# Expert routing: a slot table from TensorE products with one gather per expert, in place of 96 indirect scatters

## The chip, the cores and the metric

The kernel runs on one core of a Trainium2 chip. TensorE (PE in the profile) multiplies, and loads its stationary operand through PEld; VectorE is DVE, ScalarE is ACT, GpSimd is POOL, and SyncE (SP) issues transfers. [...] The metric is the device time of one launch in microseconds (us), the median of the runs.

## What is computed

A block with a GRU, two attentions and, at the end, a mixture of 64 experts beside a shared expert. The change touches the mixture alone (T = 2048 tokens of H = 512, E = 64 experts, K = 6 choices per token, at most CAP = 128 tokens per expert):

```python
scores = jax.nn.softmax(xf @ gate_w.T, axis=-1)
topk_w, topk_idx = jax.lax.top_k(scores, K)
flat_e = topk_idx.reshape(-1)
order = jnp.argsort(flat_e)
sorted_e, sorted_tok = flat_e[order], order // K
pos = jnp.arange(T * K) - offsets[sorted_e]          # a choice's place within its expert
buf_tok = jnp.full((E, CAP), T).at[sorted_e, pos].set(sorted_tok, mode='drop')
gx = xp[buf_tok]                                     # rows of the tokens; an empty slot has a zero row
g, u = jnp.split(jnp.einsum('ech,ehi->eci', gx, gate_up_proj), 2, axis=-1)
eo = jnp.einsum('eci,eih->ech', jax.nn.silu(g) * u, down_proj) * buf_w[..., None]
routed = jnp.zeros((T + 1, h)).at[buf_tok.reshape(-1)].add(eo.reshape(-1, h))[:T]
```

## The kernel before

The program is a row of stages. Each has its own semaphores, and between two stages all engines meet twice: at the end of the stage's block, and after POOL has cleared the semaphores (line 54 in the profile). The stages are the GRU (512 steps in order), the attention pairs, and then the three of this case.

**route_stage** (lines 1703 to 1997) works through B = 4 batches of 512 tokens, four tiles of 128 each. For a batch, PE forms y = the attention's output projection (`project`, line 1771), ACT copies it to `yb` (line 1865), PE transposes it (1781), ACT copies the transpose (1869), PE forms the gate's logits (`score`, 1792). DVE's `choose` then finds the six largest logits (1934, 1938), writes a one-hot `oh` of 24 choices x 64 experts per partition (1942), sums it to `mask` (1947), and PE counts with small bf16 products how many earlier tokens chose each expert (`place`, 1804 to 1807). DVE picks each choice's place from these counts (1960, 1964) and computes its slot number, expert x 128 + place (1966 to 1975); choices over capacity get an index past the end. POOL then scatters the whole token rows to a table `xg` in HBM, one indirect transfer for each of the 24 choices of a tile set, 96 in all (line 1898). A row carries 16 columns beside the 512: a number from which the expert stage finds where to store the result, and the token's six experts. ACT's exponentials of a batch (1873, 1874) give the weights. After the batches PE transposes the shared expert's weights (1827 to 1833, copied by ACT at 1880 to 1884), and the first batch's part of the shared expert follows (1840, 1889, 1994, 1854, 1997). POOL ends the stage by waiting for its scatters (1902).

**expert_stage** (2000 to 2216) goes through the 64 experts. PE's order for expert u is: transpose the token rows of u + 1 (2061), transpose the hidden rows of u - 1 (2081), gate and up product of u (2071), down product of u - 1 (2091). DVE copies the transposes (2171, 2177) and multiplies (2183). SP loads the gate and up weights four experts ahead (2031), ACT's queue the token rows (2034) and the down weights (2037). DVE's `destinations` (2189 to 2194) works out from the extra columns where each row of the result belongs; before it, DVE waits until an earlier store has landed, since the destination table holds four experts. POOL stores the results by an indirect transfer (2159) to `yk`, one row for each choice. ACT writes the result `eo` (2139) to two buffers in turn and waits for the store before the last.

**shared_and_combine_stage** loads `yk` and adds the six weighted rows of each token. In the GRU stage SP fills `xg` and `yk` with zeros beforehand (lines 247 to 254); a slot nobody wrote thus carries a zero row whose destination lies past the end.

Of the kernel before, what the change touches and what calls it, by code (L numbers as in the profile page):

```python
# [7 lines left out]
F32 = mybir.dt.float32  # L8
BF16 = mybir.dt.bfloat16
# [20 lines left out]
SLOTS = E * CAP  # L30
XW = D + 16
# [158 lines left out]
def gru_stage(nc, t, b_hh, next_weights):  # L190
# [8 lines left out]
    with ExitStack() as ctx:  # L199
# [16 lines left out]
        zeros = sb("zeros", [P, 1, XW])  # L216
# [25 lines left out]
        def _(sp):  # L242
# [3 lines left out]
            sp.wait_ge(zero_set, 2)  # L246
            R = 16
            xg = t.xg_dram.rearrange("(n r p) d -> n p r d", r=R, p=P)
            for n in range(SLOTS // (R * P)):
                sp.dma_start(xg[n], zeros[:].broadcast_to([P, R, XW])).then_inc(cleared, 16)  # L250
            yk = t.yk_dram.rearrange("(n r p) d -> n p r d", r=R, p=P)
            for n in range(CHOICES // (R * P)):
                sp.dma_start(yk[n], zeros[:, :, 0:D].broadcast_to([P, R, D])).then_inc(cleared, 16)
            sp.wait_ge(cleared, 16 * (SLOTS // (R * P) + CHOICES // (R * P)))

# [10 lines left out]
        def _(pool):  # L266
            nc.gpsimd.memset(zeros[:], 0.0).then_inc(zero_set, 1)
            pool.wait_ge(zero_set, 1)
            nc.gpsimd.memset(zeros[:, :, D], 1e6).then_inc(zero_set, 1)
# [1433 lines left out]
def route_stage(nc, t, su_w, sd_w, gate_up):  # L1703


    with ExitStack() as ctx:
        sem = ctx.enter_context(Sems(nc, "ro_"))

        def sb(name, shape, dt=F32):
# [6 lines left out]
        gwT, yb = sb("gwT", [P, KD, E]), sb("yb", [P, R, TT, XW])  # L1716
        above, base = sb("above", [P, 1]), sb("base", [P, B, TT])
        sil, hT = sb("sil", [P, 2, T]), sb("hT", [P, NC, T])
        lf, before, ones, carry = sb("lf", [P, P]), sb("before", [P, P], BF16), sb("ones", [P, P], BF16), sb("carry", [P, E], BF16)
        iota = sb("iota", [P, E])  # L1720
# [3 lines left out]
        pr, pk, valid, sf = sb("pr", [P, TT * K, E]), sb("pk", [P, TT * K]), sb("valid", [P, TT * K]), sb("sf", [P, TT * K])  # L1724
        slot = sb("slot", [P, B, TT * K], U32)
        py = ctx.enter_context(nc.psum_tensor("ro_py", [P, 2, 512], F32))
        pt = ctx.enter_context(nc.psum_tensor("ro_pt", [P, 2, 512], F32))
        pl = ctx.enter_context(nc.psum_tensor("ro_pl", [P, 512], F32))
        pp = ctx.enter_context(nc.psum_tensor("ro_pp", [P, 512], F32))
        pg = ctx.enter_context(nc.psum_tensor("ro_pg", [P, 2, 512], F32))  # L1730
        const_in, raw_in, wg_in = sem("const_in"), sem("raw_in"), sem("wg_in")
# [6 lines left out]
        pk_done, valid_done, product_done, kept_done, sf_done, noted, slots_ready, carried, tick = (sem(n) for n in (  # L1738
            "pk_done", "valid_done", "product_done", "kept_done", "sf_done", "noted", "slots_ready", "carried", "tick"))
        core_set, before_set, above_done, base_set, tail_set = (sem(n) for n in ("core_set", "before_set", "above_done", "base_set", "tail_set"))  # L1740
# [18 lines left out]
        def _(pe):  # L1759
# [84 lines left out]
            for c in range(NC):  # L1844
                if c >= 2:
                    pe.wait_ge(hidden_done, c - 1)
# [624 lines left out]
```

## Time and profile before

| | |
|---|---|
| three runs, median (lowest to highest) | 3966.25 us (3960.25 to 3973.56) |
| the profiled execution's time | 3962.8 us |
| its span, first to last instruction | 3961.1 us |
| busy share PE, DVE, ACT, POOL | 93%, 58%, 38%, 13% |
| mean granted TensorE clock | 0.974 |

The busy shares are means over stages with different limits; for this change the stretch from 3334 us (route_stage begins) to 3861 us (the combining stage begins) has to be read by itself. In a group of instructions the numbers after the bar are busy us, mean ns of one, and the idle time of its engine just before them with what ended it. In a timeline, the numbers are start, duration, engine, line, operation, out<-in, shape, count, and in brackets the idle time before.

### The profile page before, as it was taken

To read this page: it belongs to the slowest core of one execution; us is meant where nothing else is said; L and a number is where in the kernel's file an instruction comes from. 1 tells how busy PE (TensorE), PEld (TensorE's weight loads), DVE (VectorE), ACT (ScalarE), POOL (GpSimd) and SP (SyncE) were. 2 spreads that over 40 slices of the span, in tenths; PEclk is the share of its full clock that TensorE was granted. 3 is DMA by queue.
4 is the path that set the end of the run, shared out by engine and by line. 5 is a ranking of instruction groups with operands and counts; after the bars stand their busy time and mean duration, and the time that the engine had idled before them with its cause. 6 is when DMAs were issued, how large, how long until landed. Compare 5 with 4: busy or idle time off the path is not lost. (4 is left out here: it accounts for less than half of the span.)

```text
span 3961.1 us, 169151 instructions
## 1 busy us (share of the span) xinstructions
PE 3673.0 (93%) x68991; PEld 2358.3 (60%) x68991; DVE 2291.8 (58%) x6130; ACT 1502.0 (38%) x5279; POOL 525.1 (13%) x1107
## 2 busy tenths in 40 slices
PE   7999999999999999999799999868899998949989
PEld 3788888888888888887444444424333333525554
DVE  2566666666666666666577777734566664413338
ACT  0344444444444444444344444422444443201110
POOL 0111111101111111100122222200000000731110
PEclk9999999999999999999999999989999998979999
DMA  3910000000000000001111111020111121259977
GB/s 113 360 70 0 0 0 0 0 0 0 0 0 0 0 0 0 0 0 32 55 57 37 54 39 37 19 77 32 57 56 56 56 75 41 74 157 304 303 230 297
DMA packets 148323, 266.07 MB, mean 67 GB/s; under 512 B 23977, under 2 KB 77365, under 8 KB 144290
## 3 DMA queue, kind: packets, MB, share of 16 engines
q1 hardware_dynamic: 115874, 204.00, 14.9%
q10 hardware_dynamic: 18976, 43.01, 4.1%
q0 software_dynamic: 13408, 18.20, 1.3%
q8 instruction: 41, 0.67, 0.1%
q14 instruction: 24, 0.20, 0.0%
HBM read 148.41 MB, written 89.39 MB: 60 GB/s over the span
## 5 line engine op out<-in xcount | busy, mean ns | idle before, releaser
L318 PE MATMUL gru_prz<-ahead,h 128*4 128x160 f32 x16384 | 748.0, 300 | 9.8 <-DVE h L436 9.8
L318 PE MATMUL gru_pn<-ahead,h 128*32 128x128 f32 x16384 | 636.9, 273 | 0.0
L318 PEld LDWEIGHTS gru_pn<-ahead,h 128*32 128x32 f32 x16384 | 491.0, 110 | 35.2
L318 PEld LDWEIGHTS gru_prz<-ahead,h 128*4 128x4 f32 x16384 | 387.1, 87 | 147.4 <-DVE h L436 20.5
L417 DVE STREAM_TRANSPOSE gru_tr<-gru_prz 128x160 f32<-128x160 f32 x512 | 179.2, 350 | 467.7 <-PE gru_prz L318 467.7
L318 PE MATMUL gru_pz<-ahead,h 128*4 128x96 f32 x16384 | 433.3, 246 | 4.6 <-issue 4.6
L373 ACT ACTIVATE gru_rn<-gru_pre 128x16 f32<-128x16 f32 x512 | 119.7, 234 | 746.0 <-DVE gru_pre L420 746.0
L318 PEld LDWEIGHTS gru_pz<-ahead,h 128*4 128x4 f32 x16384 | 363.6, 87 | 6.7 <-issue 5.3
L279 POOL COPY gru_pick<-ident 128x4 f32 x512 | 96.5, 189 | 1374.1 <-PE gru_pz L311 1368.2
L950 DVE TENSOR_REDUCE da_mx<-da_ps 128x2 f32<-128x1024 f32 (+3 forms) x256 | 201.3, 817 | 130.8 <-PE da_ps L643 130.8
L436 DVE TENSOR_TENSOR_SCAN h<-gru_d 128x16 f32<-128x16 f32 (+1 forms) x1024 | 236.1, 231 | 51.9 <-ACT gru_d L380 0.9
L857 ACT ACTIVATE da_probT<-da_ps 128x1024 f32<-128x1024 f32 (+3 forms) x256 | 169.5, 702 | 193.7 <-PE da_ps L664 193.7
L341 PE MATMUL gru_pgi<-wide,gru_wst 128*128 x960 | 234.5, 326 | 3.9
L1898 POOL DMA_INDIRECT xg<-ro_yb,ro_slot x96 | 96.2, 1002 | 811.0 <-issue 810.7
L341 PEld LDWEIGHTS gru_pgi<-wide,gru_wst 128*128 128x128 f32 x960 | 143.1, 188 | 92.6 <-issue 92.6
L574 POOL TENSOR_SCALAR_AFFINE_SELECT da_probT<-da_probT 128x256 f32<-128x256 f32 x256 | 142.4, 567 | 417.6 <-ACT da_probT L857 417.6
L422 DVE STREAM_TRANSPOSE gru_tn<-gru_pn 128x128 f32<-128x128 f32 x512 | 162.6, 318 | 49.9 <-PE gru_pn L318 1.4
L311 PE MATMUL gru_pz<-gru_zin,gru_pick 128*4 128x96 f32 x4096 | 179.5, 247 | 0.0
L2071 PE MATMUL ex_pg<-ahead,ex_xT 128*128 128x384 f32 x512 | 177.9, 491 | 0.0
L367 ACT ACTIVATE gru_rn<-giT 128x16 f32 x512 | 120.2, 235 | 150.3 <-issue 147.4
L1634 DVE TENSOR_REDUCE fa_mx<-fa_ps 128x2 f32<-128x1024 f32 x128 | 150.6, 1218 | 44.6 <-PE fa_ps L1453 44.5
L376 ACT ACTIVATE gru_pn<-gru_bias_rows 128x128 f32<-128x128 f32 x512 | 144.2, 282 | 50.9 <-DVE gru_tn L422 1.4
(312 smaller groups left out, 5791.4 us busy)
## 6 DMA issues: line engine op xcount, KB each, us to landing
ahead<-in_L_ffn_gate_up_proj SPq DMA_DIRECT2D x64, 768.0 KB, 6.5
yk<-gru_zeros SPq DMA_DIRECT2D x6, 4096.0 KB, 35.5
ex_wd<-in_L_ffn_down_proj ACTq DMA_DIRECT2D x64, 384.0 KB, 5.7
ahead<-yk SPq DMA_DIRECT2D x16, 1536.0 KB, 9.2
xg<-gru_zeros SPq DMA_DIRECT2D x4, 4224.0 KB, 30.5
ex_xg<-xg ACTq DMA_DIRECT2D x64, 264.0 KB, 5.7
ahead<-wide SPq DMA_DIRECT2D x15, 1024.0 KB, 4.7
ahead<-xnT SPq DMA_DIRECT2D x15, 1024.0 KB, 4.5
```

What stands on the lines that cost most here:

```text
L311: last = nc.tensor.matmul(pz[32 * j:32 * j + B, par, 0:P - 32], pick[:, par, :], zin[:, j * P + 32:(j + 1) * P], start=True, stop=True)
L318: last = nc.tensor.matmul(rows(j), of(c), whh[:, c, j, cols], start=False, stop=True, skip_group_check=True)
L341: last = nc.tensor.matmul(pgi[:, 0:P], wst[:, k, :], xT[:, k, :, bass.ds(kb * 32 + 32, 32)], start=(k == 0), stop=(k == KD - 1))
L376: nc.scalar.activation(pn[:, 0:P], bias_rows[:], ACT.Copy).then_inc(seeded, 1)
L417: nc.vector.transpose(tr[:].rearrange("p c x -> p (c x)"), prz[:, RZ]).then_inc(tr_done, 1)
L422: nc.vector.transpose(tn[:], pn[:, 0:P]).then_inc(tn_done, 1)
L436: nc.vector.tensor_tensor_scan(t.h[:].rearrange("p c x -> p (c x)")[:, part.start * 32:part.stop * 32:2], d0[:, of, :].rearrange("p c o -> ...
L574: nc.gpsimd.affine_select(block_of, block_of, [[0, 2], [1, P]], ALU.is_ge, 0.0, base=0, channel_multiplier=-1).then_inc(kept, 1)
L857: nc.scalar.activation(probT[:, n % 2, 2 * part:2 * part + 2, n * P:T], ps[:, KBANK[2 * part]:KBANK[2 * part] + 2, n * P:T], ACT.Exp, scal ...
L950: nc.vector.tensor_reduce(mx[:, i, a, 2 * part:2 * part + 2], ps[:, bank:bank + 2, 0:(i + 1) * P], AX, ALU.max).then_inc(max_done, 1)
L1634: nc.vector.tensor_reduce(mx[:, i, 2 * half:2 * half + 2], ps[:, 2 * half:2 * half + 2, :], AX, ALU.max).then_inc(max_done, 1)
L2071: last = nc.tensor.matmul(pg[:, u % 2, 0:2 * I], xT[:, u % 2, k, :], wg[:, u, k, :], start=(k == 0), stop=(k == KD - 1))
```

## The change

Token rows are no longer scattered. SP stores the y of each batch once to a plain table `y` in HBM, row = token. To know which token sits in which slot, the kernel forms on TensorE, for every expert and place, the sum over choices of (one-hot of place) x (one-hot of expert x number): `at`, 24 choices x 128 places in bf16 (DVE), is the stationary operand, and `named` holds the one-hot of the expert times the partition number + 1 (ACT) and times 8 x tile + choice + 1 (POOL). 24 bf16 products of 128 x 128 per batch (`invert`) add up in one PSUM bank over all batches. At the end `table` on DVE splits the two sums into `row` (which token row slot p of expert e needs) and `dest` (the row of `yk` for the result; an empty slot reads row 0, and its destination lies past the end). The extra columns, the slot numbers, `valid` and `destinations` go. POOL gathers: the first four experts' rows at the end of route_stage, then one indirect gather for each expert, alternating with the stores. ACT's token loads go, and so does the zero fill of `xg` (4 transfers); the expert stage's POOL loop is written out.

The diff, cut to its core:

```diff
 # GRU stage, SP and POOL
-            for n in range(SLOTS // (R * P)):
-                sp.dma_start(xg[n], zeros[:].broadcast_to([P, R, XW])).then_inc(cleared, 16)
...
 # route_stage, SP
             sp.dma_start(suraw, su_w.rearrange("(c p) n -> p c n", p=P)).then_inc(raw_in, 16)
+            for b in range(B):
+                sp.wait_ge(y_copied, b * TT + TT)
+                sp.dma_start(y_rows[b], yb[:, b % R, :, :]).then_inc(y_stored[b], 16)
             for u in range(t.EU):
...
 # route_stage, PE
+            def invert(b):
+                pe.wait_ge(at_ready, b + 1)
+                pe.wait_ge(first_named, b + 1)
+                pe.wait_ge(second_named, b + 1)
+                for j in range(TT * K):
+                    last = nc.tensor.matmul(pi[:, 0:2 * E], at[:, j, :], named[:, j, :, :].rearrange("p n e -> p (n e)"),
+                                            start=(b == 0 and j == 0), stop=(b == B - 1 and j == TT * K - 1))
+                last.then_inc(inverted, 1)
...
             for b in range(1, B):
                 project(b, range(0, TT - 1))
                 place(b - 1)
                 project(b, range(TT - 1, TT))
                 transpose_y(b)
                 score(b)
+                invert(b - 1)
...
             for c in range(NC):
+                if c == 1:
+                    pe.wait_ge(lg_copied, B)
+                    pe.wait_ge(prod_done, B)
                 if c >= 2:
                     pe.wait_ge(hidden_done, c - 1)
                 gate_or_up(t.sgT, c, 0, gates)
                 gate_or_up(t.suT, c, 1, ups)
+                if c == 1:
+                    invert(B - 1)
...
 # route_stage, ACT (after the exponentials of a batch)
+                act.wait_ge(onehot, b + 1)
+                if b:
+                    act.wait_ge(inverted, b)
+                nc.scalar.activation(named[:, :, 0, :], oh[:], ACT.Copy, scale=nth1[:, 0:1]).then_inc(first_named, 1)
...
 # route_stage, POOL
             for b in range(B):
-                pool.wait_ge(slots_ready, b + 1)
-                pool.sem_inc(tick, 1)
-                for tt in range(TT):
-                    for k in range(K):
-                        nc.gpsimd.indirect_dma_start(
-                            out=t.xg_dram, out_offset=...slot[:, b, tt * K + k:tt * K + k + 1]...,
-                            in_=yb[:, b % R, tt, :], ...).then_inc(scattered[b], 16)
-            for b in range(B):
-                pool.wait_ge(scattered[b], ALL)
+                pool.wait_ge(onehot, b + 1)
+                if b:
+                    pool.wait_ge(inverted, b)
+                nc.gpsimd.tensor_tensor(named[:, :, 1, :], oh[:], which[:, b, :, :]..., ALU.mult).then_inc(second_named, 1)
+            for b in range(B):
+                pool.wait_ge(y_stored[b], 16)
+            pool.wait_ge(table_ready, 2)
+            for u in range(t.EU):
+                nc.gpsimd.indirect_dma_start(
+                    out=t.xg[:, u, :], in_=t.y_dram,
+                    in_offset=...t.row[:, u:u + 1]..., ...).then_inc(x_in, 16)
+            pool.wait_ge(x_in, 16 * t.EU)
...
 # route_stage, DVE, choose(b): the slot arithmetic (7 small operations) goes
+                if b:
+                    dve.wait_ge(inverted, b)
+                nc.vector.tensor_tensor(at[:], iota[:].unsqueeze(1).broadcast_to([P, TT * K, P]),
+                                        pk[:].unsqueeze(2).broadcast_to([P, TT * K, P]), ALU.is_equal).then_inc(at_ready, 1)
...
+            hidden(0)
+            hidden(1)
+            table()      # 10 operations: two on 64 x 15 elements, eight on 64
+            hidden(2)
...
 # expert_stage, ACT: load_tokens goes; POOL:
+            gather(U)
+            for e in range(1, E):
+                if e + U < E:
+                    gather(e + U)          # waits until the rows of expert e have been transposed
+                store(e - 1)               # waits for eo
+            store(E - 1)
...
 # expert_stage, DVE
-                        if not first or u == U - 1:
-                            v = (u + 1) % U
-                            dve.wait_ge(stored[v % 2], ...)
-                        destinations(q, u + 1)
...
```

## Rows read from the trace of the kernel before

**Rows 1.** Between routing and experts: length, busy PE/PEld/DVE/ACT/POOL, granted clock, DMA share, GB/s
```profile
3469.17:3510.59 41.42, 0.00 (x0) 0.00 (x0) 0.00 (x0) 0.00 (x0) 23.59 (x25) 0.53 0.09 27
```

**Rows 2.** The scatters: their group of instructions, and the last one in POOL's timeline
```profile
L1898 POOL DMA_INDIRECT xg<-ro_yb,ro_slot x96 | 96.2, 1002 | 811.0 <-issue 810.7 <-DVE ro_slot L1975 0.3
...
3499.10 0.98 POOL L1898 DMA_INDIRECT xg<-ro_yb,ro_slot  x1 [0.31 <-issue]
```

**Rows 3.** Timelines at the three stage ends, and SP's wait at line 54
```profile
3334.08 0.90 DVE L1908 TENSOR_TENSOR ahead<-ahead,ident 128x128 f32<-128x128 f32 x4 [0.91 <-PEq L54]
...
3510.59 0.06 DVE L2208 MEMSET ex_ecur<- 128x1 f32 x1 [41.42 <-PEq L54]
...
3851.99 0.98 POOL L2159 DMA_INDIRECT yk<-ex_eo,ex_dest  x1 [1.74 <-issue]
...
3861.01 5.18 PE L2278 MATMUL co_pa<-A,sgT 128*128 128x512 f32 x8 [10.50 <-PEq L54]
...
SPq L54 <- PEq L54: 0.7, 1, 0.7
```

**Rows 4.** Timelines of PE: bf16 counting products, what follows them, f32 transposes
```profile
3368.54 0.19 PE L1804 MATMUL ro_pp<-ro_carry,ro_ones 128*128 128x64 bf16 x1
...
3368.94 3.68 PE L1771 MATMUL ro_py<-ahead,A 128*128 128x512 f32 x8
...
3351.39 1.09 PE L1781 MATMUL ro_pt<-ident,ro_yb 128*128 128x128 f32 x8 [0.69 <-ACT ro_yb L1865]
```

**Rows 5.** DVE in the last batch: logits arrive, one-hot of 24 x 64
```profile
3424.55 0.42 DVE L1930 COPY ro_lg<-ro_pl 128x256 f32<-128x256 f32 x1 [4.98 <-PE ro_pl L1792]
...
3426.96 1.76 DVE L1942 TENSOR_TENSOR ro_oh<-ro_iota,ro_ef 128x1536 bf16<-128x1536 f32 x1
```

**Rows 6.** ACT: a 1024-wide pass, and the first copy of shared weights after the exponentials
```profile
L1574 ACT ACTIVATE fa_probT<-fa_ps 128x1024 f32<-128x1024 f32 x104 | 100.9, 1022 | 28.8 <-PE fa_ps L1476 28.8
...
3428.07 0.84 ACT L1880 ACTIVATE sgT<-ro_py 128x384 f32<-128x384 f32 x2
```

**Rows 7.** POOL: a product of two 512-wide operands
```profile
L567 POOL TENSOR_TENSOR da_rot<-da_qk,da_cs 128x512 f32<-128x512 f32 x32 | 40.6, 1268 | 101.7 <-ACT da_qk L800 101.7
```

**Rows 8.** PE: shared expert's first product, and its down products
```profile
3436.16 3.70 PE L1840 MATMUL ro_pg<-A,sgT 128*128 128x512 f32 x8 [0.28 <-ACT sdT L1884]
...
3457.88 10.57 PE L1854 MATMUL ro_py<-sdT,ro_hT 128*128 128x512 f32 x24 [0.85 <-DVE ro_hT L1994]
```

**Rows 9.** First experts: DVE's first copy, PE's transpose of the third expert's rows
```profile
3516.44 0.69 DVE L2171 COPY ex_xT<-ex_px 128x512 f32<-128x512 f32 x1 [5.79 <-DMA ex_kvec<-in_iota]
...
3523.14 0.63 PE L2061 MATMUL ex_px<-ident,ex_xg 128*128 128x128 f32 x4
```

**Rows 10.** PE, one step near the end, last transpose of rows; DVE's wait for stores
```profile
3833.13 0.64 PE L2061 MATMUL ex_px<-ident,ex_xg 128*128 128x128 f32 x4
...
3838.12 0.63 PE L2061 MATMUL ex_px<-ident,ex_xg 128*128 128x128 f32 x4
...
DVE ex_hit L2189 <- DMA yk<-ex_eo,ex_dest: 37.3, 41, 2.2
```

**Rows 11.** Transfers: three issue groups with median us to landing; one stretch (columns of Rows 1)
```profile
xg<-ro_yb,ro_slot POOLq DMA_INDIRECT x96, 2.3
...
ex_xg<-xg ACTq DMA_DIRECT2D x64, 264.0 KB, 5.7
...
yk<-ex_eo,ex_dest POOLq DMA_INDIRECT x64, 4.7
...
3730.00:3750.00 20.00, 20.00 (x73) 11.90 (x72) 7.79 (x28) 3.76 (x9) 3.91 (x4) 1.00 0.99 319
```

**Rows 12.** GRU steps (line 373, once per step) in and after the zero fill: ACT, clock, DMA share, GB/s
```profile
180.00:220.00 40.00, 2.81 (x12) 1.00 0.86 316
...
300.00:340.00 40.00, 2.57 (x11) 1.00 0.00 0
```

More of the change, by code:

```diff
@@ L2055, in transpose_x @@
                 v = u % U
-                pe.wait_ge(x_in[v], q * 16 + 16 * (u // U + 1))
+                if not first or u >= U:
+                    pe.wait_ge(x_in[v], q * 16 + 16 * (u // U))
                 if not first or u >= 2:
@@ L2115, in _, with step @@
             for u in range(U):
-                load_tokens(act, u, u)
                 load_down(act, u, u)
             nc.scalar.preload_act_table_set("silu_and_others")
-            def step(q, u, first, body=True, more=True, tokens=True):
-                if tokens:
-                    wait(act, xT_psum, q, u + 1)
-                    wait(act, dest_ready, q, u + 1)
-                    load_tokens(act, q * U + (u + U), u)
+            def step(q, u, first, body=True, more=True):
                 if body:
@@ L2145, in _, with gather, store @@
                     step(q, u, False)
-            step(NL - 1, 0, False, tokens=False)
+            step(NL - 1, 0, False)
             for u in range(1, U):
-                step(NL - 1, u, False, more=False, tokens=False)
-            step(NL, 0, False, body=False, more=False, tokens=False)
+                step(NL - 1, u, False, more=False)
+            step(NL, 0, False, body=False, more=False)
         @block.gpsimd
         def _(pool):
-            pool.dma_start(kvec[:], t.const["iota"][0:K].unsqueeze(0).broadcast_to([P, K])).then_inc(k_in, 16)
-            with pool.Fori(0, NL) as q:
-                for u in range(U):
-                    wait(pool, dest_ready, q, u + 1)
-                    wait(pool, eo_ready, q, u + 1)
-                    pool.sem_inc(tick, 1)
-                    nc.gpsimd.indirect_dma_start(
-                        out=t.yk_dram, out_offset=bass.IndirectOffsetOnAxis(ap=dest[:, u:u + 1], axis=0),
-                        in_=eo[:, u % 2, :], in_offset=None, bounds_check=CHOICES - 1, oob_is_err=False).then_inc(stored[u % 2], 16)
+            def gather(e):
+                pool.wait_ge(xT_psum, e - U + 1)
+                pool.sem_inc(tick, 1)
+                nc.gpsimd.indirect_dma_start(
+                    out=xg[:, e % U, :], out_offset=None, in_=t.y_dram, in_offset=bass.IndirectOffsetOnAxis(ap=t.row[:, e:e + 1], axis=0),
+                    bounds_check=B * T - 1, oob_is_err=False).then_inc(x_in[e % U], 16)
+            def store(e):
+                pool.wait_ge(eo_ready, e + 1)
+                pool.sem_inc(tick, 1)
+                nc.gpsimd.indirect_dma_start(
+                    out=t.yk_dram, out_offset=bass.IndirectOffsetOnAxis(ap=t.dest[:, e:e + 1], axis=0),
+                    in_=eo[:, e % 2, :], in_offset=None, bounds_check=CHOICES - 1, oob_is_err=False).then_inc(stored[e % 2], 16)
+            gather(U)
[4 more added lines that the diff above has]
+            store(E - 1)
             for s in range(2):
@@ L2393, in constants @@
         "before": (p[:, None] < p).astype(f),
[L2394 removed]
+        "iota": np.arange(P, dtype=f),
     }
```

152 lines of the change are left out of this document (76 added, 76 removed).

## The prediction, made before the changed kernel was run

> **What bounds the kernel now.** I read the busy times by stretch first, to find where no engine but one works. Between DVE's last addition in routing and DVE's first work for the experts lie 41.4 us in which PE, DVE and ACT do nothing and POOL alone is busy [rows 1]. The group of POOL's instructions says with what: 96 scatters of 1.00 us each, with 0.30 us between them [rows 2], so 125 us in a row; the last ends at 3500.08, 31 us after DVE is done at 3469.17 (3510.59 less the 41.42 of idle time in its row) [rows 2, 3]. So POOL sets the end of route_stage. Behind its last scatter another 10.5 us pass before any engine starts [rows 2, 3].
>
> Those 10.5 us need a closer look. A stage end without indirect transfers costs 0.9 us (DVE's row at 3334.08); the one behind the experts costs 8.0 us (POOL's last store ends at 3852.97, PE starts at 3861.01), and SP's wait at line 54 shows that only 0.7 us of such an end lie after the engines' first meeting [rows 3]. So the rest is POOL's own, before it arrives at that meeting. It is longer behind 96 indirect transfers than behind the 65 of the expert stage (64 stores and a small load): 2.5 us for 31 transfers, 0.08 us each, over a constant 2.8 us. I take it that POOL retires its transfers one by one at a stage end. Two points fix this line and don't test it.
>
> The expert stage I read from PE. One step runs from one transpose of rows to the next, 4.99 us near the end, and is PE back to back there [rows 10]; but the 61 steps from the third expert's transpose at 3523.14 to the last at 3838.12 take 315.0 us, 5.16 each [rows 9, 10]. DVE waits 41 times, 37.3 us in all, for an earlier store to land before it may work out the next destinations [rows 10]. This wait stands ahead of the copy of the hidden transposes that PE needs, so part of it reaches PE.
>
> **The change, part by part.** The sum is made on the profiled execution, 3962.8 us (span 3961.1 and 1.7 around it); the median of the runs is 3.4 us above it.
>
> *The zero fill of `xg` goes.* A GRU step takes as long beside the fill as after it (12 in 40 us in both stretches) [rows 12]: 0.
>
> *Routing, PE.* The 14 counting products of `place` follow each other in 0.40 us, 0.029 each for 64 columns [rows 4]. `invert` has 24 of 128 columns. Bounds: 24 x 0.029 = 0.7 us, and 3.3 us at the pace of the f32 transposes, 1.09 us for 8 [rows 4]. The nearest row is bf16 with half the columns: 24 x 0.058 = 1.4, and I take 1.5 with the start. Three of the four calls stand on PE's path: after the second and third batch's logits, and between the shared expert's second and third column block. The call after the last logits falls into ACT's delay, next.
>
> *Routing, ACT.* `named` of the last batch stands ahead of the copies of the shared weights, for which PE waits. It needs the one-hot, which ends at 3428.72 [rows 5]; its 1536 elements cost 1.5 us by the 1.02 us of a 1024-wide pass [rows 6] (bounds 1.0 and 2.0). With 3.0 us of `invert` before it the copies start at 3433.2 rather than at 3428.07 [rows 6]: 5.2 us later in all. In the earlier batches the pass ends before PE needs the y buffer, but only by some tenths in the first.
>
> *Routing, DVE and POOL.* `at` has 3072 elements, twice the one-hot's 1.76 us [rows 5], 3.5 us; about 1.3 us of slot arithmetic go. DVE idles 5.0 us before each batch's logits [rows 5], which hides the rest; without that cover each batch would cost 2.2 us. POOL's product of 1536 elements costs 3 x 1.27 = 3.8 us [rows 7]; PE asks for it over 10 us later.
>
> *Routing, the end.* The shared products start at 3436.16 + 5.2 = 3441.4; the three blocks take 21.7 us [rows 8]; `invert` of the last batch adds 1.5. DVE ends at 3469.17 + 5.2 + 1.5 = 3475.9. Meanwhile: two blocks end at 3455.9, `invert` at 3457.4; `table` costs at most 2 x 1.76 + 8 x 0.42 = 6.9 us [rows 5], I take 4; four gathers of 1.30 us [rows 2] are issued by 3466.6 and land 2.3 us after issue [rows 11]. That is 7 us before DVE ends, so POOL no longer decides, nor do its retirements (four of 0.08 us). The experts start at 3475.9 + 0.9 = 3476.8 instead of 3510.59: **33.8 us gained** (bounds: `invert` and `named` together 2.9 less to 5.9 more). PE's pause shrinks to some 2 us, so the granted clock, 0.53 on average in the old pause [rows 1], should stay full.
>
> *The first experts.* From the start, 3510.59, to the third expert's transpose PE needs 12.6 us now, as the rows come by transfer and DVE's first copy waits for a small load besides (5.79 us idle) [rows 9]. The rows now lie there. What is left ahead of that transpose, two sets of transposes, a copy and one product, is part of one 4.99 us step [rows 10]; I take 4.5. **8.0 us gained** (5 if the clock is low after all).
>
> *The steps.* `destinations` and its wait go; what is late next is PE itself: 4.99 us a step. 315.0 - 61 x 4.99 = 10.6; the first step stays longer, so **10 us gained** (bounds 0 and 10.6). A gather is issued three steps ahead, behind a store; behind it in POOL's order stands the next store. POOL's two issues cost 2.6 us of 4.99 [rows 2]. The landing, 2.3 us by the scatters and 5.7 by the old loads [rows 11], is hidden by 15 us.
>
> [...]
>
> *The end of the experts.* POOL now has 124 indirect transfers behind it, not 65: 59 x 0.08 = **4.7 us lost** [rows 2, 3] (bounds 0 and 4.7).
>
> *After that* nothing changes.
>
> Sum: 33.8 + 8.0 + 10.0 - 4.7 = 47.1; 3962.8 - 47.1 = 3915.7, as a median 3919.
>
> **The rivals.**
>
> (a) POOL's time at a stage end doesn't grow with its transfers, or has a limit below 124. For it: two points are no test. Then 3914.
>
> (b) The steps don't reach 4.99 because the transfers are the next bound. For it: the DMA engines are 0.99 busy [rows 11]. Against it: in that very stretch, at 319 GB/s, PE was busy for all 20 us [rows 11], and the bytes of a step fall slightly. Steps at the old 5.16: 3929. [...]
>
> (c) Slower: gathers and stores hold each other up in POOL's one queue. If it carried them one after another, a step could be no shorter than both: 2.3 (gather, by the scatters) + 4.7 (store) = 7.0 us [rows 11], and 61 x 2.0 = 122 us would be lost: 4041. It decides from 4.99 + 47.1/61 = 5.76 us a step. Against it: scatters issued 1.30 us apart land 2.3 us after issue [rows 2, 11], so the queue overlaps its transfers, and the stores have two steps until ACT needs the buffer.
>
> (d) The change doesn't free the tail, because the table is ready too late. It would have to take 11 us instead of 4 before it cost anything; each further us costs one. Not priced beyond that, as no row brings it there.
>
> **How the numbers follow.** A measurement here can tell about 0.3%, 12 us, from no change. Chances: my forecast 0.57, (a) 0.17, (b) 0.19, (c) 0.05, anything that eats nearly all of the gain 0.02. The gains' bounds added up give 28 to 56 us, so 3910 to 3938; the ends don't meet in one run, and (b) lies at 3929, so the range is 3909 to 3934. Faster 0.93, same 0.02, slower 0.05.
>
> **What would show it.** The experts' first instruction near 3477 us, with DVE's addition as the last work before it and POOL idle; `invert` near 1.5 us; DVE's first copy under 1 us after the stage's start; steps of 4.99 us throughout; some 12 to 13 us behind the last store. Wrong would be: PE waiting for gathered rows, ACT waiting for stores, steps above 5.1 us, or an `invert` near 3 us.

## The result, and the profile of the changed kernel

The changed kernel takes 3908.32 us (median of four runs, 3907.62 to 3911.95) against 3964.77 us before (four runs, 3960.25 to 3973.56): ratio 0.985, 95% interval 0.9837 to 0.9863, 56 us less. Forecast were 3919.0 us, 3909 to 3934. The direction and the place of the gain were right; the time lies 0.7 us below the range. On the profiled executions, 47.1 us were forecast, and 54.3 came (3962.8 to 3908.48; the spans fell from 3961.1 to 3906.8). Stage by stage, from the first instructions of each stage in both traces:

| stretch | before, us | changed, us | difference | forecast |
|---|---|---|---|---|
| start to routing | 3334.08 | 3335.91 | +1.8 | 0 |
| routing | 176.51 | 141.57 | -34.9 | -33.8 |
| experts' start to the third expert's copy | 13.39 | 5.03 | -8.4 | -8.0 |
| 61 steps | 314.81 | 304.90 | -9.9 | -10.0 |
| rest to the end of the last store | 14.18 | 14.18 | 0 | 0 |
| last store to the combining stage | 8.04 | 3.71 | **-4.3** | **+4.7** |
| combining | 100.04 | 101.48 | +1.4 | 0 |

One row is off, by 9.0 us: what lies behind the last store. The first and the last row are differences between executions: over fourteen traces, this case's kernels and variants, routing starts between 3333.9 and 3338.6 whether or not `xg` is filled with zeros, and the combining stage, which the change leaves alone, takes 100.0 to 101.5.

The end of routing and the start of the experts in the changed kernel's timeline (start, duration, engine, line, operation, out<-in, shape, count, in brackets the idle time before):

```profile
3455.87 1.50 PE L1817 MATMUL ro_pi<-ro_named,ro_at 128*128 128x128 bf16 x24
...
3466.05 1.00 POOL L1928 DMA_INDIRECT xg<-y,row  x1 [0.30 <-issue]
...
3475.68 0.69 DVE L2045 TENSOR_TENSOR wide<-wide,ro_py 128x512 f32<-128x512 f32 x1 [1.89 <-PE ro_py L1871]
...
3477.48 1.21 PE L2105 MATMUL ex_px<-ident,xg 128*128 128x128 f32 x8 [1.84 <-PEq L52]
3478.24 1.29 DVE L2221 COPY ex_xT<-ex_px 128x512 f32<-128x512 f32 x2 [1.88 <-PE ex_px L2105]
...
3481.67 0.63 PE L2105 MATMUL ex_px<-ident,xg 128*128 128x128 f32 x4
```

POOL's last gather is issued 9.6 us before DVE's last addition, and 1.1 us behind that addition the experts begin; compare [rows 1 to 3], where DVE is done 41.4 us early. DVE's first copy starts 0.8 us into the stage rather than 5.9 [rows 9].

The expert stage in one stretch, and its end (the windows' columns are those of [rows 1]):

```profile
3570.00:3670.00 100.00, 100.00 (x362) 59.70 (x361) 27.42 (x60) 18.55 (x40) 40.92 (x41) 1.00 1.01 314
```

```profile
3800.61 0.98 POOL L2202 DMA_INDIRECT yk<-ex_eo,dest  x1 [1.74 <-ACT ex_eo L2178]
...
3805.30 6.64 PE L2310 MATMUL co_pa<-A,sgT 128*128 128x512 f32 x8 [6.17 <-PEq L52]
```

PE is busy for the whole 100 us, and 59 of the 61 steps are 4.99 us (the first 5.41, the last 5.15; of before's, 23 were above 5.05). Behind the last store lie 3.7 us; in [rows 3] it was 8.0 from 3852.97 to 3861.01. The gathers cost what [rows 2] said, and their landing is slower than that of the loads they replaced (5.7, [rows 11]), hidden three steps ahead:

```profile
xg<-y,row POOLq DMA_INDIRECT x64, 7.9
yk<-ex_eo,dest POOLq DMA_INDIRECT x64, 5.9
```

### The profile page after: what moved, and what is told of

It reads as the page before. It is cut to its first block and busy times, and to the rows that moved or that the text cites. A ratio compares the mean times of both kernels' runs of the same rounds, so it can differ in the third digit from the quotient of the medians.

```text
span 3906.8 us, 168625 instructions
## 1 busy us (share of the span) xinstructions
PE 3668.3 (94%) x69056; PEld 2363.5 (60%) x69087; DVE 2267.9 (58%) x5855; ACT 1507.9 (39%) x5283; POOL 506.0 (13%) x1077
## 3 DMA queue, kind: packets, MB, share of 16 engines
q1 hardware_dynamic: 109874, 190.92, 14.5%
## 5 line engine op out<-in xcount | busy, mean ns | idle before, releaser
L420 DVE TENSOR_TENSOR_SCAN gru_narg<-gru_tn,gru_rn 128x64 f32<-128x64 f32 x512 | 149.4, 292 | 17.5
```

Source lines behind the costliest of these rows:

```text
L420: nc.vector.tensor_tensor_scan(narg[:].rearrange("p c o -> p (c o)"), tn[:, 0:KD * 32:2], rn[:].rearrange("p c o -> p (c o)"), 0.0, ALU.mu ...
```

## The experiments

The diffs are cut to the lines that make the experiment; what was expected stands word for word as it was put on record before the run.

### What POOL's time at a stage's end depends on

The trace also keeps POOL's DRAIN, the instruction with which it leaves a stage (it is not counted as busy). Before, it takes 7.89 us behind the scatters and 5.37 behind the experts; the prediction had put 7.7 and 5.2 us down to transfers there (96 and 65 of 0.08 us, above a constant 2.8). In the changed kernel it takes 0.38 us behind the four gathers of routing and 1.52 us behind the 124 transfers of the experts. The lines of the kernel before, then those of the changed one (ns least, median and most, then when it starts):

```profile
L1706 POOLq DRAIN  x1: 7892/7892/7892, 3501.6 to 3501.6; - x1
L2006 POOLq DRAIN  x1: 5368/5368/5368, 3854.3 to 3854.3; - x1
...
L1699 POOLq DRAIN  x1: 380/380/380, 3470.0 to 3470.0; - x1
L2054 POOLq DRAIN  x1: 1523/1523/1523, 3802.9 to 3802.9; - x1
```

In the changed kernel's expert stage one issue, the 114th, stands still on the way, 2.19 us where the gather before it waited 0.31:

```profile
3760.21 1.02 POOL L2195 DMA_INDIRECT xg<-y,row  x1 [0.31 <-issue]
3763.89 1.01 POOL L2202 DMA_INDIRECT yk<-ex_eo,dest  x1 [2.66 <-ACT ex_eo L2178]
3767.09 1.02 POOL L2195 DMA_INDIRECT xg<-y,row  x1 [2.19 <-issue]
```

**probe_counts** sets indirect transfers of its own into stages that have none.

```diff
 # filter stage (112), full attention (200), combining stage (48)
+        @block.gpsimd
+        def _(pool):
+            idle_transfers(nc, t, sem, pool, 112)
 # with t.far[:] = 1000000
+def idle_transfers(nc, t, sem, pool, n):
+    done = sem("probed")
+    for _ in range(n):
+        nc.gpsimd.indirect_dma_start(
+            out=t.nowhere, out_offset=bass.IndirectOffsetOnAxis(ap=t.far[:, 0:1], axis=0),
+            in_=t.ident[:], in_offset=None, bounds_check=P - 1, oob_is_err=False).then_inc(done, 16)
+    pool.wait_ge(done, 16 * n)
```

> The changed kernel, with indirect transfers added on POOL in three stages that have none: 112 in the filter stage, 200 in the full attention, 48 in the combining stage. All their rows are out of range, so they write nothing; the computation is whole. Read: how long POOL's drain at the end of each of these stages lasts. Theory A (every indirect transfer of a stage costs 0.081 us at its end; fitted on 96, 65 and 4 transfers): 9.2, 16.3 and 4.0 us. Theory B (POOL retires in passing once about 106 to 113 transfers lie open, so that only the rest is left for the end): 48 still costs 4.0, while 112 or 200 leave clearly less than 9.2 and 16.3, and one or more issues stand still for about 2 us on the way, as the one at the 114th transfer of the expert stage of the changed kernel did. Theory C (the short drain of 1.5 us behind 124 transfers comes from gathers and stores taking turns with waits, or from code that is not a loop, not from the count): 112 and 200 back to back cost 9.2 and 16.3.

Measured, in the filter stage, the full attention and the combining stage, 9.20, 7.15 and 3.97 us:

```profile
L1061 POOLq DRAIN  x1: 9195/9195/9195, 2754.2 to 2754.2; - x1
L1341 POOLq DRAIN  x1: 7153/7153/7153, 3088.9 to 3088.9; - x1
L2273 POOLq DRAIN  x1: 3968/3968/3968, 3887.6 to 3887.6; - x1
```

The rows out of range were not written: POOL's queue has 11520 packets more than in the changed kernel, 32 for each of the 360 transfers, but 0.20 MB more in all, where their rows (64 KB a transfer) would be 23.6 MB. The queue (packets, MB, share of 16 engines) in the changed kernel and here:

```profile
q0 software_dynamic: 10816, 27.33, 2.2%
...
q0 software_dynamic: 22336, 27.53, 2.4%
```

Counts of 48 and 112 cost 0.082 us each; 200 cost as much as 87, and 87 is 200 - 113. The 114th of them, in the full attention, stood still for 2.97 us, where the 111th to 113th came 0.30 us behind the one before:

```profile
2951.86 0.98 POOL L59 DMA_INDIRECT nowhere<-ident,far  x1 [0.30 <-issue]
2955.80 1.80 POOL L59 DMA_INDIRECT nowhere<-ident,far  x1 [2.97 <-issue]
```

Theory B holds, as far as the count of open transfers goes; A and C fall.

**fewer_gathers** stays below the limit in the changed kernel's own stage.

```diff
 # expert_stage, PE: no wait for rows that are not gathered
-                if not first or u >= U:
+                if v < 2 and (not first or u >= U):
                     pe.wait_ge(x_in[v], q * 16 + 16 * (u // U))
 # expert_stage, POOL
             def gather(e):
+                if e % U >= 2:
+                    return
                 pool.wait_ge(xT_psum, e - U + 1)
```

> The changed kernel without the gathers of every third and fourth expert (30 of 60 in the expert stage; those experts work on old rows, so part of the computation is left out): 94 indirect transfers in the expert stage instead of 124, with the same straight code and the same waits. Theory A: drain 7.7 us at the end of the stage, though the kernel with 124 showed 1.5, so A needs something else for that kernel. Theory B (a limit between 96 and 124 that 94 does not reach): 7.7 us, no issue that stands still, and the end comes about 6 us later than in the changed kernel although 30 gathers less are issued. Theory C (turns of gathers and stores, or code that is not a loop): about 1.2 us, and the time stays within 1 us of the changed kernel or below.

Measured: drain 7.73 us behind 94 transfers, no issue that stood still, 9.9 us behind the last store. One run took 3911.37 us. Fewer transfers, a longer end:

```profile
3798.58 0.98 POOL L2204 DMA_INDIRECT yk<-ex_eo,dest  x1 [1.74 <-ACT ex_eo L2178]
...
3809.49 1.19 PE L2312 MATMUL co_pa<-A,sgT 128*128 128x512 f32 x1 [12.40 <-PEq L52]
```

**idle_first** turns the limit to use in the kernel before.

```diff
 # route_stage, POOL, ahead of the first batch
+            idle_transfers(nc, t, sem, pool, 20)
```

> The kernel before with 20 indirect transfers more, at the start of routing, while POOL has nothing to do; all their rows are out of range, so they write nothing, and the computation is whole. Routing then has 116 indirect transfers instead of 96. Theory A (0.081 us each at the stage's end): drain 9.5 us instead of 7.9, the kernel 1.6 us slower. Theory B (at the 114th open transfer POOL retires those that have landed, in one go): the 94th scatter stands still for some 2 us, the drain at the end is 0.4 to 1 us, and the kernel is about 5 us faster although it does more (ratio 0.9988); the drain behind the experts stays at 5.4.

A miss: drain 7.89 us, the cost of 96, and no issue stood still (the 111th to 116th came 0.30 us behind the one before). The 20 transfers added 640 packets to POOL's queue, 14048 for 13408, and 0.01 MB, as in the three variants below; ratio to before 1.001 (0.9998 to 1.0023). Theory B in that form, "all that have landed", was wrong. Two variants asked why.

**idle_unawaited** and **idle_between** change the waiting and the place.

```diff
 # both: idle_transfers returns done and does not wait; at the end of the stage
+            pool.wait_ge(done, 320)
 # idle_between alone, in place of the call ahead of the first batch
             for b in range(B):
+                if b == 2:
+                    done = idle_transfers(nc, t, sem, pool, 20)
                 pool.wait_ge(slots_ready, b + 1)
```

> As idle_first (the kernel before with 20 indirect transfers that write nothing at the start of routing), but POOL awaits their landing only at the end of the stage, not right behind them. idle_first showed a drain of 7.9 us, as for 96, and no issue that stood still. H1 (POOL clears by itself what has landed when it then has nothing to do for some 10 us): 7.9 again. H2 (POOL's own wait for their landing, with issues behind it, is what clears them): 116 count, the 94th scatter stands still for about 2 us, drain 0.4 to 1 us. H3 (transfers of another target are not counted with the scatters): 7.9.

> The kernel before with the 20 transfers that write nothing between the second and the third batch's scatters, back to back with them and not awaited there. They delay the scatters behind them by 26 us, so the kernel is some 25 us slower by that alone; read are the drain and the issues. H1 and H2 of idle_unawaited: 116 count, an issue near the 114th stands still for about 2 us, and the drain falls to 0.4 to 1 us. H3 (another target, not counted): 7.9 us.

Measured: 7.89 us, and 7.57 us, the cost of 92 = 116 - 24; no issue stood still in either (0.30 us ahead of the 111th to 116th). H2 falls; H1 and H3 don't give 92. But 20 is the number of added transfers, with a semaphore of their own, and 24 the number of the first batch's scatters, with theirs. That gave a rule, an estimate of mine from these drains: when 113 lie open, POOL clears all up to the last transfer of the semaphore whose last one is oldest. In the changed kernel six semaphores take turns, and the oldest last one is the 106th.

**shared_semaphore** tests it: the order of idle_unawaited, other semaphores.

```diff
-        scattered = [sem(f"scattered{b}") for b in range(B)]
+        first, later = sem("scattered0"), sem("scattered1")
+        scattered = [first] + [later] * (B - 1)      # the 20 count on later
```

> As idle_unawaited (the kernel before with 20 indirect transfers that write nothing at the start of routing), but these 20 count on the same semaphore as the scatters of the second to fourth batch; the first batch keeps its own. Same 116 transfers in the same order. Rule S, formed on the drains so far: when 113 transfers lie open, POOL clears, ahead of the 114th, all up to the last one of that semaphore whose last transfer is the oldest (113 with one semaphore in probe_counts; 106 in the expert stage of the changed kernel with six in turn; 20 in idle_first; 24 in idle_between; 1 and then 106 in rows_on_pool). Here that is the first batch's last scatter, the 44th transfer: 72 remain, and the drain lasts 5.9 us. H1 of idle_unawaited (POOL clears in its idle time of 12 us behind the 20) and H3 (another target is not counted): 7.9 us as there. No limit at all (0.081 us each): 9.5 us.

Measured: 5.93 us. The stage behind begins 8.5 us after the last scatter, not 10.5:

```profile
3500.03 0.98 POOL L1909 DMA_INDIRECT xg<-ro_yb,ro_slot  x1 [0.30 <-issue]
...
3509.52 0.06 DVE L2219 MEMSET ex_ecur<- 128x1 f32 x1 [39.40 <-PEq L54]
```

The drains of the case against open at the end x 0.0817 + 0.05 us (the first five lines fix the two figures). What was cleared on the way follows, in the last seven lines, from the rule on the semaphores. That rule was formed on these drains; only the last line was forecast by it:

```
stage of kernel                  transfers  cleared on the way  open  by the rule  drain, us
changed kernel, routing              4            0               4      0.38        0.38
probe_counts, combining             48            0              48      3.97        3.97
fewer_gathers, experts              94            0              94      7.73        7.73
before, routing                     96            0              96      7.89        7.89
probe_counts, filter               112            0             112      9.20        9.20
before, experts                     65            0              65      5.36        5.37
probe_counts, attention            200          113              87      7.16        7.15
changed kernel, experts            124          106              18      1.52        1.52
late_gathers, experts              128          106              22      1.85        1.85
rows_on_pool, experts              129        1 + 106            22      1.85        1.85
idle_first, routing                116           20              96      7.89        7.89
idle_between, routing              116           24              92      7.57        7.57
shared_semaphore, routing          116           44              72      5.93        5.93
```

### What stretched the steps

**own_columns** does the part of the change that I had named as the cause, alone.

```diff
-        dest = sb("dest", [P, U], U32)
+        dest = sb("dest", [P, E], U32)
 # DVE, before destinations(q, u + 1)
-                            dve.wait_ge(stored[v % 2], ...)
```

> The kernel before, with one part of the change alone: the destinations of every expert get a column of their own (64 instead of 4), so DVE does not wait for an earlier store to land; rows are still scattered, loaded and the destinations still worked out. POOL's stores and DVE's rounds of the expert stage are written out instead of looped. My theory (the wait for stores is what stretches the steps): 61 steps of 4.99 to 5.00 us instead of 5.16, 10 us less, ratio 0.9975. Rival (transfers bound the steps, and the change gained by moving fewer bytes): steps stay at 5.16, ratio 1.000. At the end of the experts, 65 indirect transfers from code that is not a loop: theories A and B say a drain of 5.4 us as before, theory C (loop or not) about 1 us, so 4 us less again.

Ratio to before 1.0011 (1.0001 to 1.002): nothing gained, and the 61 steps took 321.7 us. They were 4.99 us in runs of up to 23, with nine of 6 to 8.6 us between them. The rows came too late; DMA groups (KB each, median us to landing), PE's waits for rows (us in all, times, the longest, which is the stage's start), and the first of the late ones:

```profile
ahead<-in_L_ffn_gate_up_proj SPq DMA_DIRECT2D x64, 768.0 KB, 9.7
ex_wd<-in_L_ffn_down_proj ACTq DMA_DIRECT2D x64, 384.0 KB, 9.6
ex_xg<-xg ACTq DMA_DIRECT2D x64, 264.0 KB, 10.4
...
PE ex_px L2061 <- DMA ex_xg<-xg: 61.5, 9, 46.1
```

```profile
3595.24 0.63 PE L2061 MATMUL ex_px<-ident,ex_xg 128*128 128x128 f32 x4
3602.40 0.74 PE L2061 MATMUL ex_px<-ident,ex_xg 128*128 128x128 f32 x4 [2.01 <-DMA ex_xg<-xg]
```

Around that wait the landing of ACT's loads had grown: of the down weights from 8.5 us (issued at 3570.6) to 15.4 (3590.6), of the rows from 12.5 (3576.3) to 15.9 (3586.3); SP's in the same stretch grew from 9.7 to 10.8 only. My reason falls: without the wait for stores, PE waits for the rows in ACT's queue, 15.4 us in 8 times beyond the stage's start. At the end of the stage the drain was 5.37 us behind 65 transfers, from code that is not a loop, so theory C falls here as well.

**light_weights** keeps the wait and moves fewer bytes.

```diff
-                    if more:
+                    if more and v % 2 == 0:
                         load_down(act, q * U + (v + U), v % U)
```

> The kernel before with fewer bytes to move and nothing else: the down weights of every second expert are loaded once and not again (192 KB less per step on average; those experts use another expert's down weights, so part of the computation is changed). The wait of DVE for stores stays. By the packets of the trace of before a step asks 5.06 us of all 16 DMA engines, the dropped loads 0.7 of them. Theory T (the steps of before were stretched by transfers near their limit; the wait for stores only passes it on, as stores land late): 4.3 us of transfers a step, stores land within about 3 us, DVE's wait for them falls from 37 us to under 10, steps of 4.99 us, 10 us less (ratio 0.9975). Theory W (the wait costs what it costs, whatever else is moved; my reason in the prediction): wait about 37 us, steps 5.16, ratio 1.000.

Ratio 0.9971 (0.9961 to 0.9981); 305.4 us for the 61 steps. DVE's wait for stores is 6.5 us in 9 times, against 37.3 in 41 [rows 10] (the first line below, what ended DVE's idle time ahead of its line 2189: us, times), and the stretch below it moves 277 GB/s with DMA engines 0.84 busy:

```profile
  DMA yk<-ex_eo,ex_dest: 6.5, 9
...
3570.00:3670.00 100.00, 99.92 (x360) 59.11 (x360) 37.84 (x140) 18.52 (x40) 19.62 (x20) 1.00 0.84 277
```

The stores landed 3.6 us after issue, not 4.7 [rows 11]. So the wait was late because transfers were: theory T over W. The wait itself is still there, and the steps come within 0.5 us of the changed kernel's 304.9. But T in the form "16 engines are full" did not survive the next run.

**more_bytes** loads the changed kernel's transfers.

```diff
 # SP, behind load_gate_up in each step
+                    sp.dma_start(t.spill[e], t.sdT[0:64, 0, :]).then_inc(spilled, 16)
```

> The changed kernel with one store more per step: 64 rows of 2 KB to memory that nobody reads, from SP behind its load of weights (60 of them). By the packets of the trace a step of the changed kernel asks 4.90 us of all 16 DMA engines where PE takes 4.99; the store adds 64 packets of about 0.13 us, 0.5 us over 16 engines. Theory T (transfers lie right behind PE, and the changed kernel's steps reach 4.99 because gathered rows move in larger packets): 5.4 us a step, about 25 us more. Theory W (transfers are far from their limit; only the wait for stores stretched the steps of before): steps stay at 4.99, within 2 us.

No step was longer: 304.6 us for 61, 3906.30 us in the one run, at 339 GB/s:

```profile
3570.00:3670.00 100.00, 100.00 (x362) 59.58 (x361) 27.45 (x60) 18.82 (x41) 41.08 (x41) 1.00 1.01 339
```

A busy share of 1.01 at 339 GB/s, and of 1.01 at 314 in the changed kernel: the share was no sign of a limit in bytes, and my 4.90 us per step, made of packet durations, was no demand. Theory T misses. The steps are those of theory W, but its reason, the wait for stores, had fallen with own_columns; what is left is which queue carries what, and in which packets.

**rows_on_pool** is own_columns with the row loads on POOL's queue.

```diff
-                    load_tokens(act, q * U + (u + U), u)
 # POOL, where the changed kernel gathers
+                        load_tokens(pool, e + U, e % U)
```

> The kernel before with a column of its own for each expert's destinations (as in own_columns: no wait of DVE for stores), and with the loads of scattered rows issued from POOL's queue, not from ACT's, at the places where the changed kernel gathers. Same rows, same 2112-byte packets, same number of loads. Theory Q (ACT's queue was the slow one: with rows and down weights it had 648 KB a step, and in own_columns its landings grew from 8.5 to 16 us until rows came too late): steps of 4.99 us throughout, down weights landing within about 8 us, 10 us less in the expert stage than before (before: 315 us for 61 steps). Theory P (the packets of 2112 bytes are what costs, whichever queue carries them; the change gained by moving rows in packets of 4 KB): PE still waits for rows several times and the 61 steps take 312 to 320 us. At the end of the stage 129 transfers of POOL, 65 of them plain loads: if plain ones count like indirect ones, an issue stands still at the 114th and the drain is 1.5 to 1.9 us; if they do not, 5.2.

Ratio 0.9966 (0.9953 to 0.9979). 54 of the 61 steps take 4.99 us, the first 5.41 and six 5.1 to 5.9, 308.2 us together; PE waits 2.1 us for rows beyond the stage's start, not 15.4. Landings, and PE's waits for rows:

```profile
ex_wd<-in_L_ffn_down_proj ACTq DMA_DIRECT2D x64, 384.0 KB, 7.6
ex_xg<-xg POOLq DMA_DIRECT2D x64, 264.0 KB, 7.7
...
PE ex_px L2061 <- DMA ex_xg<-xg: 53.7, 6, 51.6
```

The steps are those of theory Q but for six, 13.5 us less than own_columns' 321.7. But the packets did not stay the same: the 17.3 MB of rows left ACT's queue (q10) with 9216 packets and came to POOL's (q0) with 5120. In the trace of own_columns the rows move in 8192 packets of 2112 bytes, in that of rows_on_pool in 4096 of 4224. The queues (packets, MB, share of 16 engines) in own_columns and here:

```profile
q10 hardware_dynamic: 18976, 43.01, 4.2%
q0 software_dynamic: 13408, 18.20, 1.3%
...
q0 software_dynamic: 18528, 35.50, 2.9%
q10 hardware_dynamic: 9760, 25.70, 2.3%
```

So the run does not tell theory Q from P, the other queue from the larger packets. Packets of 2112 bytes alone did not stretch the steps: in light_weights the rows moved in them on ACT's queue, beside fewer weights, and the 61 steps took 305.4 us. The last 3.3 us to the changed kernel are open, too; the scatter between executions is as large (with gathered rows the 61 steps took 304.6 to 304.9 us in four traces, 306.3 in that of late_gathers and 310.0 in that of probe_counts).

### The experts' start, and the end of routing

**late_gathers** undoes one part: the first four gathers move into the expert stage.

```diff
 # route_stage, POOL
-            for u in range(t.EU):
-                nc.gpsimd.indirect_dma_start(out=t.xg[:, u, :], ...)
 # expert_stage, POOL (PE now waits for these rows, too)
-            gather(U)
+            for e in range(U + 1):
+                gather(e)
```

> The changed kernel with one part undone: the first four gathers are issued in the expert stage, not at the end of routing. My theory (the 8 us at the start of the experts are rows that already lie there): the gathers go out 1.30 us apart from 0.6 us after the stage's start, land 4 us after issue or up to 7 under the weight loads, so the transpose of the third expert's rows comes 7 to 11 us after the start instead of 4.2, PE's clock falls in the pause, and the time grows by 4 to 8 us (ratio to the changed kernel 1.001 to 1.002). Rival (the start is set by the weights or the clock, not by rows): within 1 us. Routing itself should end at the same time, since DVE is last there and not POOL.

3919.28 us (3917.84 to 3919.76), ratio to before 0.9872 (0.9856 to 0.9889). Routing ends as early as in the changed kernel; PE then waits for the first rows, which land 7.7 us after issue:

```profile
3476.52 1.12 POOL L2189 DMA_INDIRECT xg<-y,row  x1 [42.22 <-issue]
...
3484.22 1.13 PE L2098 MATMUL ex_px<-ident,xg 128*128 128x128 f32 x4 [10.38 <-DMA xg<-y,row]
...
3490.16 0.63 PE L2098 MATMUL ex_px<-ident,xg 128*128 128x128 f32 x4
```

The third expert's transpose comes 14.5 us after the stage's start at 3475.6 instead of 4.2: 10.3 us lost, more than expected (the first product took 3.79 us against 2.85 in the changed kernel, as the granted clock from 3484.2 to 3490.0 was 0.62 behind PE's pause, against 1.00 in the changed kernel from 3477.5 to 3482.0). The rows' early place is worth what the prediction gave it, and a little more.

**named_later** shortens routing's chain.

```diff
 # ACT, in the batch loop
-                nc.scalar.activation(named[:, :, 0, :], oh[:], ...)   # last batch only
 # ACT, behind the copies of the shared weights
+            name_first(B - 1)
```

> The changed kernel with ACT's pass over the last batch's one-hot moved behind the copies of the shared weights, which PE waits for; nothing is left out. My theory of routing's end (a chain from ACT's copies over PE's shared products to DVE's additions): the copies start 1.6 us earlier, so do the shared products and the end of routing; the product that needs the pass stands behind the second column block and does not notice. 1.6 us less, 0.04%, to be read in the trace rather than in the time. Rival (the copies wait for PE's transposes or for the loads, not for ACT): the end of routing stays 141.5 us behind its start.

Routing takes 138.73 us (3338.37 to 3477.10) instead of 141.57: 2.8 us less. The copies begin 96.7 us into the stage instead of 98.8, straight behind the exponentials (2.1 us and not 1.6, as the pass had also waited 0.59 us for the one-hot):

```profile
3434.86 0.28 ACT L1899 ACTIVATE ro_ev<-ro_v,ro_nv 128x8 f32<-128x8 f32 x1
3435.05 0.84 ACT L1907 ACTIVATE sgT<-ro_py 128x384 f32<-128x384 f32 x2
```

The rest of the 2.8 us is in PE's transposes of the shared weights behind the first copy. They are the same work in all three kernels; the first six of them in the kernel before, in the changed kernel and in named_later:

```profile
3428.59 1.54 PE L1827 MATMUL ro_py<-ident,ahead 128*128 128x128 f32 x6 [3.41 <-ACT sgT L1880]
...
3435.25 1.15 PE L1839 MATMUL ro_py<-ident,ahead 128*128 128x128 f32 x6 [4.62 <-ACT sgT L1903]
...
3435.57 0.92 PE L1839 MATMUL ro_py<-ident,ahead 128*128 128x128 f32 x6 [2.45 <-ACT sgT L1907]
```

The granted clock in these transposes was 0.50 in before, 0.75 in the changed kernel (a mean: the records of all traces have two levels, 0.5 and 1) and 1.00 in named_later. In the time, the 2.8 us can't be told: 3908.75 us (3905.12 to 3910.26), ratio to before 0.9852 (0.9832 to 0.9871), as routing began 2.5 us later in that execution. It is the better order, shown in the trace of the stage only.

## Why the prediction was right, and where it was wrong

- **Zero fill: 0.** Held, as far as executions that differ by up to 5 us can tell. [rows 12] has 12 steps in one stretch and 11 in the other, not 12 in both; step by step they are 3.49 us in the fill and 3.53 after it, so the reading stands.
- **Routing: 33.8, measured 34.9.** `invert` 1.34 us a call (1.5 taken), `named` 1.57 (1.5), `at` 3.36 (3.5), POOL's product 2.76 (3.8), the copies 4.8 us later (5.2), `table` 3.5 (4), the gathers 1.3 us apart as forecast. The gathers landed 3.9 us after issue and not 2.3, which 9.6 us of cover hid. The path fell 1.1 us shorter, and 0.8 of that is in no term of the sum: from ACT's first copy of shared weights to the shared products before took 8.1 us and the changed kernel 7.3, with the faster transposes shown under named_later. PE's pause is 1.84 us, and the granted clock stays at 1.00 in it.
- **The experts' start: 8.0, measured 8.4.** The third transpose comes 4.2 us after the start, forecast 4.5; late_gathers shows the cause.
- **The steps: 10, measured 9.9.** The number held, the reason did not. I put 10 us on DVE's wait for stores, but own_columns without this wait gained nothing, and light_weights with it gained nearly all (305.4 us), by taking on average 192 of 648 KB a step off ACT's queue. The wait was a sign of late transfers. The change took the rows out of ACT's queue and moved them in packets of 4096 bytes, not 2112; rows_on_pool did the first and, with packets of 4224 bytes, nearly the second (308.2 us). Which of the two it was, and whether it would do with the wait kept, no run shows. The number was in part luck: 314.8 us are the shortest steps of the kernel before on record, and four other executions of the same stage took 319.1 to 327.3. Rival (b), that transfers bind next, was right for the kernel before without its wait and wrong for the changed one; I had dismissed it with a stretch in which PE was busy, which own_columns has too, for 23 steps at a time.
- **Bytes, and the gathers' landing.** The 319 GB/s of [rows 11] were no ceiling: the changed kernel's combining stage moved 432 GB/s from 3812 to 3820 us. A gather landed in 7.9 us where the load had taken 5.7, but in the changed kernel SP's weights also landed in 8.1 us instead of 6.5, and ACT's in 7.5 instead of 5.7; what POOL's queue by itself adds, no run tells. Hidden, the gathers' landing cost nothing: 59 of the 61 steps took 4.99 us.
- **The end of the experts: 4.7 lost, measured 4.3 gained.** This is the step that failed. The 0.08 us for each open transfer were right: the measured slope is 0.0817; that POOL retires them one by one is not shown. Wrong was to carry a line through 96 and 65 on to 124: the drain of 1.52 us is that of 18, with 106 cleared ahead of the 114th. And the bounds, "0 and 4.7", had no gain in them, though no row excluded one; the best bounds of all parts then add up to 36.7 + 8.0 + 10.6 = 55.3 us (not 56), and with these 4.3 us they would have reached past what came. Rival (a) named a limit below 124, and then priced it as no loss (3914), as if the stage's end stayed at 8.0 us; with the 3.7 us that the limit left, the sum would have been 3962.8 - 47.1 - 9.0 = 3906.7 on the profiled execution, against 3908.48.
- **What would show it**: all signs came but one. "12 to 13 us behind the last store" were 3.7. Of the signs of being wrong, one came without its loss: ACT did wait for stores, 17 times, 45.8 us in all (the line below), and in that execution 59 steps were 4.99 us all the same.
- **Slower, rival (c)**: POOL's queue carries a gather and a store per step, and 59 of 61 steps are 4.99 us. The room was smaller than argued: two steps were not always enough for a store to land before ACT needed the buffer.

```profile
ACT ex_eo L2178 <- DMA yk<-ex_eo,dest: 45.8, 17, 4.2
```

## What to carry to other kernels

A cost per item that was fitted on two points holds between them; where a change takes the count beyond both, bound it on both sides of zero: here a limit at 113 lay between the points and the forecast. A wait that shows in the profile may only pass on that a queue is late: before you credit its removal with its full length, ask what lands late behind it, and compare the landing times of each queue's loads rather than the busy share of all DMA engines.

## What the runs showed of the hardware

- Each indirect transfer cost POOL 1.0 us of issue, 0.3 us to the next, and 0.082 us when POOL left the stage, unless it was cleared before. Where more than 113 were issued in a stage, the drain was shorter than for all of them. By the table, a part had been cleared ahead of the 114th: 2.7 us of standstill for 113 (probe_counts), 1.9 for 106 (changed kernel), none to be seen for 20, 24 or 44, whose clearing is read from the drain alone. Which part fits the rule on the semaphores, as the table shows; what in POOL does this, and why small parts cost no standstill, no run shows. Plain transfers on POOL's queue count as well (rows_on_pool, 65 of its 129; that the small load, alone on its semaphore, is the 1 in its row of the table is the rule's reading, borne out by the standstill at the 115th transfer there).
- DMA engines 1.01 to 1.03 busy moved 286 (own_columns), 314 (changed kernel) and 339 GB/s (more_bytes) in the same 100 us. In these stretches the share was no measure of how much more could be moved.
- The expert stage of the kernel before is not steady: its 61 steps took 314.8 us in the profile shown, and 319.1 to 327.3 in four variants that leave that stage alone (idle_first, idle_unawaited, idle_between, shared_semaphore). With gathered rows they took 304.6 to 310.0 in six traces, so most of this scatter is gone with the change.
